# Self-attention: GpSimd adds the roots of two heads in one operation of 1024 columns

## The diff under test

GpSimd's addition takes two heads, 1024 columns, in one operation in place of one head, 512 columns. `f_rdy` goes up by one for each pair, and each wait for it asks for half the count.

```diff
             def add_root(k):
 
                 g.wait_ge(root_rdy, k + 1)
-                for n in range(R * k, R * k + R):
-                    g.tensor_tensor(Y[:, n % YR], Y[:, n % YR], Zr[:, n % ZR], ALU.add).then_inc(f_rdy, 1)
+                for n in range(R * k, R * k + R, 2):
+                    y = Y[:, n % YR:n % YR + 2]
+                    g.tensor_tensor(y, y, Zr[:, n % ZR:n % ZR + 2], ALU.add).then_inc(f_rdy, 1)
@@ root(b, g), halved
-                    wait(act, f_rdy, R * k - ZR + R)
+                    wait(act, f_rdy, (R * k - ZR + R) // 2)
@@ log(b, g)
-                act.wait_ge(f_rdy, R * k + R)
+                act.wait_ge(f_rdy, (R * k + R) // 2)
@@ square(b, h)
-                wait(dve, f_rdy, n - ZR + 2)
+                wait(dve, f_rdy, (n - ZR + 2) // 2)
@@ after the self-attention
-            dve.wait_ge(f_rdy, B * H)
+            dve.wait_ge(f_rdy, B * H // 2)
```

## What the kernel has to compute

```python
def _L0_attn_ref(x, Wq, Wk, Wv, Wo):
    q = split_heads(x @ Wq.T)
    k = split_heads(x @ Wk.T)
    v = split_heads(x @ Wv.T)
    ...
    diff_sq = jnp.maximum(q_norm_sq + k_norm_sq - 2.0 * qk, 0.0)
    denom = jnp.maximum((1.0 - CURV * q_norm_sq) * (1.0 - CURV * k_norm_sq), 1e-06)
    cosh_arg = jnp.maximum(1.0 + 2.0 * CURV * diff_sq / denom, 1.0)
    distance = jnp.where(cosh_arg > 1.0, jnp.arccosh(jnp.maximum(cosh_arg, 1.0 + 1e-12)), 0.0)
    attn = jax.nn.softmax(-distance, axis=-1)
    out = jnp.einsum('bhnm,bhmd->bhnd', attn, v)
    ...
```

## Baseline

| | us |
|---|---|
| median of three runs | 807.98 |
| lowest, highest | 806.82, 812.69 |
| the profiled execution, its own time | 812.46 |
| its span in the profile | 810.6 |
| busy in the span: TensorE | 689.8 |
| VectorE | 635.7 |
| ScalarE | 575.7 |
| GpSimd | 496.1 |

### One profiled run, no edit

The page is one execution under the profiler, slowest core; times in us unless marked ns, Lnnn a source line. Parts: engine busy times, 40 slices in busy tenths (PEclk is TensorE's granted clock), DMA queues, the critical chain, the costliest instruction groups (busy, mean ns, idle before and its releaser), DMA issues.

```text
span 810.6 us, 17968 instructions
## 1 busy us (share of the span) xinstructions
PE 689.8 (85%) x5674; PEld 462.6 (57%) x5674; DVE 635.7 (78%) x1661; ACT 575.7 (71%) x932; POOL 496.1 (61%) x657
## 2 busy tenths in 40 slices
PE   5456789788898887889999999999997968999994
PEld 3244455555565545544544544544443958999993
DVE  7899989999999889696888988988947763444444
ACT  4427999999999988415768768678766645777770
POOL 4518786687876796432635578787566474455442
PEclk9655555555555555555999999999999998999998
DMA  9990000000000200044044111010142312222228
GB/s 292 335 329 3 2 1 1 1 1 0 1 1 1 76 0 1 1 114 127 2 127 110 32 39 50 21 38 15 35 124 79 101 57 70 74 68 74 73 56 278
DMA packets 61165, 56.96 MB, mean 70 GB/s; under 512 B 10129, under 2 KB 53009, under 8 KB 60945
## 3 DMA queue, kind: packets, MB, share of 16 engines
q1 hardware_dynamic: 56464, 46.31, 20.0%
q0 software_dynamic: 4608, 9.51, 3.5%
HBM read 25.04 MB, written 28.66 MB: 66 GB/s over the span
## 4 chain that ended last, share of the span: by engine, by line
PE 43%; DVE 23%; issue 12%; POOL 11%; ACT 5%; DMA 4%; SPq 2%; DVEq 0%; ACTq 0%; POOLq 0%
PE slot L1540 7%; DVE S_FB L1719 5%; PE ops L1563 4%; DVE S_YZ L1731 4%; PE ops L1430 4%; POOL rows L858 3%; PE slot L1242 3%; PE bps L1563 3%; PE ops L1265 3%; DVE S_YZ L1752 3%; PE slot L1405 3%; POOL B_ROW L467 3%; PE slot L1414 2%; DVE X_junk L1782 2%; PE bps L1279 2%
## 5 line engine op out<-in xcount | busy, mean ns | idle before, releaser
L696 POOL TENSOR_TENSOR S_YZ<-S_YZ 128x512 f32<-128x512 f32 x128 | 183.0, 1464 | 61.1 <-ACT S_YZ L982 60.9
L1034 ACT ACTIVATE B_W<-slot 128x512 f32<-128x512 f32 x256 | 139.1, 596 | 74.3 <-PE slot L1414 74.2
L1242 PE MATMUL slot<-S_UQT,S_UKT 32*128 32x256 f32 x256 | 85.5, 484 | 55.6 <-DVE S_YZ L1731 54.8
L1782 DVE CUSTOM_DVE_ANT_0 X_junk<-tps,X_MB 128x512 bf16<-128x512 f32 x165 | 109.9, 688 | 18.3 <-PE tps L1389 15.5
L904 POOL DMA_INDIRECT picks<-F_ROUT,F_GOAL x80 | 77.8, 973 | 71.3 <-DVE F_ROUT L2249 53.5
L1165 ACT ACTIVATE F_HB<-slot,B_B 128x128 f32<-128x128 f32 (+1 forms) x284 | 82.0, 395 | 38.7 <-PE slot L1540 35.7
L1242 PEld LDWEIGHTS slot<-S_UQT,S_UKT 32*128 32x128 f32 x256 | 57.5, 303 | 86.2 <-DVE S_YZ L1731 70.9
L1719 DVE TENSOR_SCALAR S_FB<-slot 128x512 f32<-128x512 f32 x128 | 84.7, 684 | 15.3 <-PE slot L1246 14.7
L1246 PE MATMUL slot<-S_GQT,S_GKT 32*128 32x256 f32 x256 | 86.1, 456 | 0.0
L1731 DVE SCALAR_TENSOR_TENSOR S_YZ<-slot,S_FB 128x512 f32<-128x512 f32 x128 | 83.4, 682 | 1.6
L1752 DVE SCALAR_TENSOR_TENSOR S_YZ<-S_YZ 128x1024 f32<-128x1024 f32 x50 | 81.1, 1625 | 0.0
(11 more groups left out here) (359 smaller groups left out, 1672.2 us busy)
## 6 DMA issues: line engine op xcount, KB each, us to landing
rows<-S_blank SPq DMA_DIRECT2D x17, 1040.0 KB, 12.2
B_W<-w1T SPq DMA_DIRECT2D x16, 256.0 KB, 5.0
F_W<-w2T SPq DMA_DIRECT2D x16, 256.0 KB
F_RIN<-rows SPq DMA_DIRECT2D x62, 65.0 KB, 1.9
X_CT<-ctxT SPq DMA_DIRECT2D x8, 256.0 KB, 5.4
B_MBR<-B_MBT SPq DMA_DIRECT2D x16, 128.0 KB, 2.4
B_W<-picks SPq DMA_DIRECT2D x8, 256.0 KB, 8.1
B_W<-picks SPq DMA_DIRECT2D x4, 384.0 KB, 5.5
```

The lines of the kernel that those rows point to most:

```text
L696: g.tensor_tensor(Y[:, n % YR], Y[:, n % YR], Zr[:, n % ZR], ALU.add).then_inc(f_rdy, 1)
L1034: act.activation(W[:, at + i, 2 * j:2 * j + 2, :].rearrange("p t n -> p (t n)"), e_bank(k, i), ACT.Exp, scale=SCALE).then_inc(e_rdy, 1)
L1242: ins = pe.matmul(slot[n % 2][:, 0, kt * N:(kt + 1) * N], UKT[r:r + 32, p, g, kt * P:(kt + 1) * P], UQT[r:r + 32, p, g, :], start=True, st ...
L1782: dve.tensor_tensor_reduce(out=junk[:, i, :], in0=bank, in1=MB[:, c % 2, t, :], scale=1.0, scalar=-3.0e38, op0=ALU.add, op1=ALU.max, accum ...
```

## Timing with the edit

The kernel now needs 2.0% more time.

The kernel with adds of 1024 columns takes 826.33 us (median of ten, 824.2 to 827.07), the kernel before in the same comparison 807.88 us (806.55 to 813.15). The ratio is 1.0203, interval 1.0176 to 1.023: slower, by 18.4 us in the medians and by 16.4 us by the ratio, which is that of the means. The executions of the kernel before stand at two levels, six at 806.6 to 808.0 us and four at 812.7 to 813.2; its profiled one (812.46) was at the upper level and the one after took 825.38, so the two traces show 12.9 us of the difference.

What follows compares the result with a forecast made beforehand. The prediction took the self-attention to be bound by ScalarE and VectorE, nearly full and waiting on each other. Of about +21 us on VectorE it let half reach the end: 808 + 10 = 818 us, range 807 to 829.

Steps and rivals of the forecast that it cites:

- The exclusion: Self-attention: VectorE's squares and GpSimd's adds take turns at SBUF by whole operations; 47 squares lose 20.9 us before the change.
- Twice the loss on VectorE: Self-attention: a square hitting an add waits for half of an operation twice as long, about +21 us on VectorE.
- Nothing lost by the hand-over of pairs: Self-attention, GpSimd's adds: nobody waits for a single head, so no hand-over gets later by count.
- GpSimd's saving is worth nothing: Self-attention: GpSimd saves its fixed cost 64 times, but it has 61 us of idle time.
- Half of it reaches the end: VectorE's idle time, 1.3 to 2.4 us in 30, absorbs some of +21 us; half reaches the end: 808 + 10.

## Review

### Why the prediction was right, and where it was off

**Main cause of the outcome.** The kernel is 18.4 us slower since the 50 squares of VectorE, the operations that make y (y + 2) from two inputs in SBUF (both are y), spent 100.3 us in place of 81.1 us: a square that meets an add of GpSimd stands still until the add ends, and the add is now 2.37 us long in place of 1.27. The mean wait of those that were kept waiting went from 0.765 to 1.425 us, at 28 of them in place of 27. With the squares replaced by operations with one SBUF input, which leaves the product y (y + 2) out, adds of 512 and of 1024 columns took 800.4 and 798.2 us: the loss was gone.

**The exclusion: right.** The prediction read from the spread of durations that the two engines take turns by whole operations. One meeting in the trace of the kernel after shows it: a square starts at 202.46 us, 0.13 us into an add, the add ends at 204.70, and the square ends at 205.78. The Trainium skill, in "SBUF — State Buffer", section "Who interferes with whom", says that an instruction of VectorE with two SBUF inputs contends with one of GpSimd that reads SBUF. The Trainium skill says in "SBUF — State Buffer", section "SBUF: two separate sides", that whichever of the two starts first has the shared ports for its whole instruction and the other is blocked. The trace agrees for adds of 1024 columns, with the 2.17 us that a square waited at most for an add of 2.37. With each head's add split into two of 256 columns (0.73 us each) a square did not always get in behind the add that it met: four stood through five adds in a row, 3.4 us each. The Trainium skill also says, in "SBUF — State Buffer", section "Who interferes with whom", that an instruction of VectorE with at most one SBUF input outside the two-port modes does not contend. The trace agrees: the 50 operations with one SBUF input that stood in the squares' place took 1205 to 1212 ns each beside GpSimd's adds, of either width.

**Twice the loss on VectorE: right.** The prediction doubled the squares' loss, +21 us; they grew by 19.2 us (81.1 to 100.3). This needs the meetings to stay as many, which it took for granted; it held here (27 and 28) but not in general: with adds of 2048 columns there were 18.

**Nothing lost by the hand-over of pairs: right.** The prediction said that nobody waits for a single head. Counting pairs with adds still one head wide took 808.1 us against 808.3.

**GpSimd's saving is worth nothing: right.** The prediction set it aside, as GpSimd has idle time. GpSimd saved 17.1 us of busy time, and its wait for ScalarE's roots grew from 60.9 to 82.6 us.

**Half of it reaches the end: too small.** The prediction let 10 us of 21 through, on the ground that VectorE's idle time takes up some, and gave 818 us, within a range that held the measured 826.3. The half was taken and not read from any row, so that the range was wide enough is in part luck. Measured, 18.4 us arrived in the medians; in the two traced executions 12.9, and there the last exponential of the self-attention starts 13.0 us later (343.1 us in place of 330.1), two thirds of the 19.2 us by which the squares grew. The idle time did shrink, from 15.3 to 10.3 us ahead of the operation of VectorE that waits for TensorE's products, which is 5 us and no more. What the term left out is where the wait stands: ahead of the square's result, on the way to ScalarE's root. A delay of some 19 us (an estimate from the 50 reductions of 0.45 us that made it, less their overlap) on VectorE behind the squares cost 11.2 us in the medians and moved the last exponential by 7.8 us; the same delay ahead of them cost 16.2 us and moved it by 13.0. The roots' wait for squares was 13.2 us before, 20.0 and 24.5 with the two delays, and 27.4 with the change. So a wait in front of a result that a second full engine needs costs more than the same time behind it.

**What stays open.** The difference of the medians is 5.5 us larger than that of the two traced executions (18.4 and 12.9 us); these 5.5 us are seen in the times alone, and no trace shows where they lie. Nor do the runs show why a square stood through five adds of 256 columns, when it never stood through more than one add of 512, 1024 or 2048.

### What to carry to other kernels

Before two operations of GpSimd are joined to save their fixed cost, look at what VectorE does meanwhile: if it runs operations with two SBUF inputs, the length of GpSimd's operation sets the length of the wait. The sign in a profile is an untouched group whose shortest duration stays while its mean and maximum rise. Splitting the adds further was no remedy here: adds of 256 columns in a row shut VectorE out for longer, and the kernel took 820.3 us. A wait counts most where it stands ahead of a result that another full engine needs.

### What the runs showed of the hardware

GpSimd's addition of f32 takes 712, 1253, 2342 and 4511 ns at best for 256, 512, 1024 and 2048 columns: about 2.13 ns a column ((2342 - 1253) / 512) and some 0.16 us besides. A square of VectorE with two SBUF inputs (1.21 us at best) waited for less than one add at 512, 1024 and 2048 columns (at most 1.14, 2.17 and 3.95 us). With adds of 256 columns back to back it did not always get in between them: 3.4 us through five adds, four times, and 7.0 us through fourteen operations once. A reduction on VectorE that reads one SBUF input never waited: 447 to 459 ns for 300 columns, 1205 to 1212 ns for 1024.
